# Sixteen row scores at sixteen head positions in a fused attention and mixture-of-experts kernel

## The chip, the core and the metric

The kernel runs on one core of one Trainium2 chip. The metric is the device time of one execution in microseconds (us); less is better. The core has five engines that run their own instruction streams and meet at semaphores: TensorE (PE, with its weight loads shown as PEld), VectorE (DVE), ScalarE (ACT), GpSimd (POOL) and SyncE (SP), which here only issues DMAs.

## The reference

Sixteen sequences of 256 tokens with 128 channels go through two transformer layers with 16 heads of width 8, and then through a mixture of 32 experts. What this document is about is the transformer part:

```
for i in range(2):                                   # layers
    h = layernorm(x, ln1_g[i], ln1_b[i])
    q, k, v = h @ wq[i] + bq[i], h @ wk[i] + bk[i], h @ wv[i] + bv[i]     # 16 heads of 8
    att = softmax(where(allowed, q @ k.T / sqrt(8), -inf))                # 256 x 256 a head
    x = x + (att @ v) @ wo[i] + bo[i]
    h2 = layernorm(x, ln2_g[i], ln2_b[i])
    x = x + gelu(h2 @ w1[i] + b1[i]) @ w2[i] + b2[i]                      # 128 -> 512 -> 128
x = x0 + layernorm(layernorm(x, lnf_g, lnf_b))
```

Behind it come the router, the experts (tokens scattered to 160 places an expert, two products, a silu, a third product), a gather, and a last layernorm with its residual.

## The kernel before

**Items and steps.** An item is one sequence in one layer, 32 in all. The program is a software pipeline over steps: in a step each engine runs its own `step(w)`, and `w` names the item that is at each stage. `w.proj` is being projected to q, k and v, `w.next` has its row maxima taken, `w.cur` has its attention computed, `w.post` gets its attention output and output projection, `w.last` its feed-forward part, and `w.old` and `w.router` the layernorms behind the second layer. Every engine's step is a loop over `j`, the sixteen **head positions**, and the other stages' work is tied to a position by an `if j == ...`. Each engine runs its program in the order in which it is written.

**What stands at a head position.** TensorE makes the transposed scores of head `j` of `w.cur` (`column_blocks`, three matmuls, lines 970 to 972) in one of the two PSUM banks `st_ps`, and ScalarE takes their exponential (line 872) into `probs`. A bank is free again when the exponential of the head two before is done, so TensorE waits for `exp` ahead of the column blocks of each head. The maximum that a softmax needs is folded into those products as extra rows, and has to be known a step earlier. For that TensorE also makes the plain scores of `w.next` (`row_scores`, line 962, two matmuls a head) in one of the two banks `sm_ps`, and VectorE takes the largest value of each row (line 779, 128x512 to 128x2). The row scores of head `h` wait until the maximum of head `h - 2` is taken (semaphore `maxed`).

**The order around the change.** It is written by hand. TensorE makes one head's row scores at positions 0 to 10, at position 10 those of heads 11, 12 and 13 as well, at 11 those of head 14 and at 12 those of head 15; positions 13 to 15 have none. At position 8 the first feed-forward product of `w.last` fills `ma_ps` and `mb_ps` (line 1093). ScalarE takes the gelu of both right behind the exponential of head 8 (line 925), with an activation table loaded ahead of it and the exponential's table loaded again behind it. At position 12 TensorE makes the second feed-forward product (line 1105, which needs all four gelus), at 13 it weighs the values (line 984) and turns the attention output of `w.post` (line 1120, copied to `yT` by ScalarE, line 932), and at 15 it makes the output projection (line 1128), which goes to `ma_ps` too and so waits for `ffn_out`.

VectorE takes the maxima in the order of the heads, with short other work at some positions (statistics of layernorms, the minus-maximum rows at 8 and 10). Behind all sixteen positions stand the feed-forward residual (line 838: `ma_ps` added into `x_inner`, semaphore `ffn_out`), the attention residual (line 845, `attn_out`) and its statistics.

Of the kernel before, what the change touches and what calls it, by code (L numbers as in the profile page):

```python
# [20 lines left out]
ALU = mybir.AluOpType  # L21
# [3 lines left out]
P = 128  # L25
# [101 lines left out]
def _build(nc, ctx, ins, out):  # L127
    def sb(name, shape, dt=F32):
        return ctx.enter_context(nc.sbuf_tensor(name, shape, dt))

    def ps(name, shape, dt=F32):
        return ctx.enter_context(nc.psum_tensor(name, shape, dt))
# [3 lines left out]
    def sem(name):  # L136
        if name not in sems:
            sems[name] = ctx.enter_context(nc.semaphore(name))
        return sems[name]

    def due(value):

        return value > 0
# [8 lines left out]
    XR = sb("x_inner", [P, NT * P])  # L153
# [75 lines left out]
    ma_ps = ps("ma_ps", [P, 512])  # L229
# [4 lines left out]
    def x_of(buf, b):  # L234

        return buf[:, b * 2 * P:(b + 1) * 2 * P]
# [459 lines left out]
    def _(dve):  # L696
# [5 lines left out]
        def aggregate(key, o):  # L702
            dve.wait_ge(sem(f"bn_{key}"), 2 * o + 2)
            for t in range(2):
                dve.bn_aggr(mv[key][:, t, :], bn[key][:, t, :]).then_inc(sem(f"mv_{key}"), 1)  # L705
# [68 lines left out]
        def step(w):  # L774
            for j in range(H):
# [51 lines left out]
                if j == 12 and w.final is not None:  # L827
# [3 lines left out]
                        dve.wait_ge(sem("sub_f2"), f)  # L831
                    stats("f2", fin, None)
                    aggregate("f2", f)
            if w.last is not None:
                e = w.last
                dve.wait_ge(sem("w2_mm"), e.o + 1)
                dve.wait_ge(sem("b2_add"), e.o + 1)
                dve.tensor_tensor(x_of(XR, e.b), ma_ps[:, 0:2 * P], x_of(XR, e.b), ALU.add).then_inc(sem("ffn_out"), 1)  # L838
            if w.pre is not None and w.pre_waits:
                project_stats(w.pre)  # L840
            if w.post is not None:
# [15 lines left out]
        last.then_inc(sem("stack_const"), 1)  # L857

        run_steps(dve, step, -2)
        vector_tail(dve)  # L860

# [83 lines left out]
    def _(pe):  # L945
# [12 lines left out]
        def row_blocks(bank, item, h):  # L958

            rows = slice(0, ROW_MAX)  # L960
            for a in range(2):
                last = pe.matmul(bank[:, a, :], qst[item.p][rows, h, a * P:(a + 1) * P],  # L962
                                 kst[item.p][rows, h, a * P:a * P + T], start=True, stop=True)
            return last

        def column_blocks(bank, item, h):

            rows = slice(0, ROWS)
            q, k = qst[item.p], kst[item.p]
            pe.matmul(bank[:, 0, 0:P], k[rows, h, 0:P], q[rows, h, 0:P], start=True, stop=True)  # L970
            pe.matmul(bank[:, 0, P:T], k[rows, h, T:KW], q[rows, h, P:T], start=True, stop=True)  # L971
            return pe.matmul(bank[:, 1, :], k[rows, h, P:T], q[rows, h, :], start=True, stop=True)  # L972
# [26 lines left out]
        def row_scores(k, h):  # L999

            if h % 8 == 0:
                if due(96 * (k.o + 1)):
                    pe.wait_ge(sem(f"stack_in{h // 8}"), 96 * (k.o + 1))
            if due(16 * k.o + h - 1):
                pe.wait_ge(sem("maxed"), 16 * k.o + h - 1)
            row_blocks(sm_ps[h % 2], k, h).then_inc(sem("sm_mm"), 1)

        def step(w):
            for j in range(H):
                if w.cur is not None:  # L1010
# [8 lines left out]
                    if due(16 * k.o + j - 1):  # L1019
                        pe.wait_ge(sem("exp"), 16 * k.o + j - 1)  # L1020
                    column_blocks(st_ps[j % 2], k, j).then_inc(sem("st_mm"), 1)
                if w.next is not None and j <= 10:
                    row_scores(w.next, j)
                if w.next is not None and j in (10, 11, 12):

                    for h in {10: (11, 12, 13), 11: (14,), 12: (15,)}[j]:
                        row_scores(w.next, h)
                if j == 0 and w.proj is not None:
                    c = w.proj
                    if due(c.o):  # L1030
# [69 lines left out]
                if j == 12 and w.last is not None:  # L1100
                    e = w.last
# [20 lines left out]
                if j == 15 and w.post is not None:  # L1122
# [7 lines left out]
                    last.then_inc(sem("wo_mm"), 1)  # L1130

        run_steps(pe, step)
        tensor_tail(pe)

# [22 lines left out]
```

## Time and profile before

| | before |
|---|---|
| median of 3 runs | 1010.34 us (1009.6 to 1011.45) |
| the profiled execution, its own time | 1007.14 us |
| its span, first to last instruction | 1005.3 us |
| PE busy | 726.2 us (72%) |
| DVE busy | 621.3 us (62%) |
| ACT busy | 580.6 us (58%) |
| mean granted TensorE clock | 0.902 |

The profiled execution is a little shorter than the median of the others. The steps with attention lie between about 60 and 800 us. A busy share is an average over parts of the program with different limits, and a matmul's row is longer than the time after which the next one starts, so busy time alone doesn't tell which engine sets the pace. The granted clock is that of TensorE as the throttle let it run, 1.00 for 2.4 GHz and 0.50 for 1.2 GHz.

### The profile page before, as it was taken

The page shows a single profiled execution, that of the slowest core. Times are in us where ns is not written, and L with a number is a line of the kernel's source. Part 1 is how long each engine was busy: PE and PEld are TensorE (multiplying, and loading weights), DVE is VectorE, ACT ScalarE, POOL GpSimd, SP SyncE. Part 2 cuts the span into 40 slices and gives each one's busy share as a digit, 9 for nine tenths or more (in the row PEclk, how much of TensorE's full clock was granted, in tenths as well). Part 3 has the DMA queues.
Part 4 walks back from the last instruction along what each step waited for, and adds up shares of the span by engine and source line. Part 5 has one row for each costly group of instructions (what it writes and reads, how often), then busy time and mean ns, then how long its engine had stood idle before and what let it go on. Part 6 is the DMA issues. An engine that isn't in the chain of part 4 may idle for free.

```text
span 1005.3 us, 19481 instructions
## 1 busy us (share of the span) xinstructions
PE 726.2 (72%) x6571; PEld 513.5 (51%) x6572; DVE 621.3 (62%) x1776; ACT 580.6 (58%) x1147; POOL 483.4 (48%) x765
## 2 busy tenths in 40 slices
PE   0137897888888989988998888989888764019700
PEld 0114465656566666666666666666565553019600
DVE  0346676757777767787777767878776226304445
ACT  0514576767776667777777777777867522003323
POOL 2123333434555554656565554656453674740074
PEclk9997999999999999999999999999999876558955
DMA  4152245552222222322222222223220000143224
GB/s 106 31 147 70 73 161 156 147 147 74 69 61 76 66 62 61 76 66 62 80 62 61 78 64 66 74 64 81 73 65 27 2 1 0 52 104 82 57 62 105
DMA packets 82723, 74.67 MB, mean 74 GB/s; under 512 B 26048, under 2 KB 70080, under 8 KB 82624
## 3 DMA queue, kind: packets, MB, share of 16 engines
q1 hardware_dynamic: 80576, 69.23, 26.4%
q0 software_dynamic: 2048, 4.20, 1.6%
q8 instruction: 53, 0.87, 0.4%
q14 instruction: 46, 0.38, 0.1%
HBM read 47.38 MB, written 25.23 MB: 72 GB/s over the span
## 4 chain that ended last, share of the span: by engine, by line
PE 51%; DVE 9%; POOL 9%; DMA 8%; issue 8%; ACT 8%; SPq 6%; POOLq 0%; ACTq 0%; DVEq 0%
PE pv_ps L984 10%; PE sm_ps L962 7%; PE ma_ps L1105 6%; DVE maxes L779 4%; PE st_ps L972 4%; POOL xbuf_d L283 3%; PE st_ps L970 3%; POOL probs L288 3%; PE mb_ps L1057 3%; PE sm_ps L515 3%; PE ma_ps L1093 3%; DMA q_stack<-nm_rows 2%; DMA k_stack<-k_parts_d 2%; SPq L550 2%; PE mb_ps L1093 2%
## 5 line engine op out<-in xcount | busy, mean ns | idle before, releaser
L779 DVE TENSOR_REDUCE maxes<-sm_ps 128x2 f32<-128x512 f32 x512 | 336.9, 679 | 75.5 <-PE sm_ps L962 72.8
L872 ACT ACTIVATE probs<-st_ps 128x512 f32<-128x512 f32 x512 | 290.5, 600 | 147.8 <-PE st_ps L972 144.8
L962 PE MATMUL sm_ps<-k_stack,q_stack 113*128 113x256 bf16 x1024 | 196.6, 279 | 60.9 <-DVE maxes L779 40.4
L970 PE MATMUL st_ps<-q_stack,k_stack 116*128 116x128 bf16 x512 | 114.7, 224 | 45.0 <-ACT probs L872 28.5
L962 PEld LDWEIGHTS sm_ps<-k_stack,q_stack 113*128 113x128 bf16 x1024 | 89.0, 98 | 100.9 <-DVE maxes L779 70.2
L984 PE MATMUL pv_ps<-probs,v_pad 128*32 128x256 f32 x2048 | 138.8, 389 | 0.2 <-ACT probs L872 0.2
L972 PE MATMUL st_ps<-q_stack,k_stack 116*128 116x256 bf16 x512 | 138.7, 274 | 0.0
L971 PE MATMUL st_ps<-q_stack,k_stack 116*128 116x128 bf16 x512 | 112.3, 219 | 0.0
L970 PEld LDWEIGHTS st_ps<-q_stack,k_stack 116*128 116x128 bf16 x512 | 50.3, 98 | 88.7 <-ACT probs L872 50.8
L654 POOL TENSOR_TENSOR rest<-qk,parts 128x512 f32<-128x512 f32 x32 | 37.0, 1156 | 114.2 <-ACT parts L909 114.2
L631 POOL TENSOR_TENSOR rs_post<-mv_post,eps_mh 128x2 f32<-128x2 f32 x32 | 6.3, 196 | 177.3 <-DVE mv_post L705 177.3
L1105 PE MATMUL ma_ps<-w,gel 128*128 128x128 f32 x512 | 76.9, 315 | 2.2 <-ACT gel L925 2.2
L984 PEld LDWEIGHTS pv_ps<-probs,v_pad 128*32 128x32 f32 x2048 | 53.7, 110 | 48.2 <-ACT probs L872 13.4
L1105 PEld LDWEIGHTS ma_ps<-w,gel 128*128 128x128 f32 x512 | 74.0, 230 | 4.3 <-ACT gel L925 3.7
L288 POOL DMA_INDIRECT probs<-ybuf_d,slot_out x32 | 30.9, 965 | 69.3 <-issue 69.3
L845 DVE TENSOR_TENSOR x_inner<-ma_ps,x_inner 128x256 f32<-128x256 f32 x32 | 13.6, 425 | 75.7 <-PE ma_ps L1128 75.7
L971 PEld LDWEIGHTS st_ps<-q_stack,k_stack 116*128 116x128 bf16 x512 | 50.9, 99 | 10.4
L404 DVE TENSOR_TENSOR rest<-sm_ps,qk 128x160 f32<-128x160 f32 x32 | 10.4, 326 | 63.6 <-ACT qk L310 63.6
L972 PEld LDWEIGHTS st_ps<-q_stack,k_stack 116*128 116x128 bf16 x512 | 49.7, 97 | 0.0
L925 ACT ACT_TABLE_LOAD x31 | 39.8, 1283 | 15.0 <-PE ma_ps L1093 14.9
L661 POOL TENSOR_TENSOR parts<-rest,parts 128x512 bf16<-128x512 f32 x32 | 37.0, 1156 | 15.4 <-DVE parts L820 15.4
L838 DVE TENSOR_TENSOR x_inner<-ma_ps,x_inner 128x256 f32<-128x256 f32 x32 | 13.6, 425 | 49.1 <-PE ma_ps L1105 49.1
(171 smaller groups left out, 1498.3 us busy)
## 6 DMA issues: line engine op xcount, KB each, us to landing
k_stack<-k_parts_d SPq DMA_DIRECT2D x64, 144.0 KB
q_parts_d<-parts SPq DMA_DIRECT2D x32, 192.0 KB, 2.1
k_parts_d<-parts SPq DMA_DIRECT2D x32, 192.0 KB, 2.6
q_stack<-q_parts_d SPq DMA_DIRECT2D x64, 96.0 KB
k_stack<-k_parts_d SPq DMA_DIRECT2D x64, 96.0 KB
q_stack<-q_parts_d SPq DMA_DIRECT2D x64, 64.0 KB
k_parts_d<-parts SPq DMA_DIRECT2D x32, 96.0 KB, 2.7
k_stack<-k_parts_d SPq DMA_DIRECT2D x64, 48.0 KB
```

What stands on the lines that cost most here:

```text
L288: pool.indirect_dma_start(yg[:, n, :], None, ybuf_d, bass.IndirectOffsetOnAxis(ap=slot_out[:, n:n + 1], axis=0)).then_inc(sem(f"y_in{n // ...
L654: pool.tensor_tensor(rest[:, :], qk32[:, :], parts[:, 0, :], ALU.subtract).then_inc(sem("rest"), 1)
L779: dve.tensor_reduce(maxes[w.next.p][:, j, :], sm_ps[j % 2][:, :, :], AX.X, ALU.max).then_inc(sem("maxed"), 1)
L872: act.activation(probs[:, j % 8, :], st_ps[j % 2][:, :, :].rearrange("p a b -> p (a b)"), ACT.Exp, scale=SCALE).then_inc(sem("exp"), 1)
L925: act.activation(gel[:, c, :], src[:, (c % 2) * T:(c % 2 + 1) * T], ACT.Gelu, bias=cols[:, 7 + c, a.l:a.l + 1]).then_inc(sem("gelu"), 1)
L962: last = pe.matmul(bank[:, a, :], qst[item.p][rows, h, a * P:(a + 1) * P], kst[item.p][rows, h, a * P:a * P + T], start=True, stop=True)
L970: pe.matmul(bank[:, 0, 0:P], k[rows, h, 0:P], q[rows, h, 0:P], start=True, stop=True)
L971: pe.matmul(bank[:, 0, P:T], k[rows, h, T:KW], q[rows, h, P:T], start=True, stop=True)
L972: return pe.matmul(bank[:, 1, :], k[rows, h, P:T], q[rows, h, :], start=True, stop=True)
L984: last = pe.matmul(pv_ps[32 * g:32 * g + 32, s * T:(s + 1) * T], vpad[item.p][:, t, 8 * s + 2 * g + u, :], probs[:, h % 8, t * T:(t + 1) * T],
L1093: last = pe.matmul(bank[:, c * T:(c + 1) * T], w1[a.l][:, (2 * m + c) * P:(2 * m + c + 1) * P], h2T[:, :], start=True, stop=True)
L1105: last = pe.matmul(ma_ps[:, t * P:(t + 1) * P], gel[:, c, t * P:(t + 1) * P], w2[e.l][:, c, :], start=(c == 0), stop=(c == NCH - 1))
```

## The change

Two things. TensorE makes one head's row scores at each of the sixteen positions: heads 11, 12, 13, 14 and 15 go from positions 10, 10, 10, 11 and 12 to their own. VectorE adds the feed-forward residual behind the maximum of head 13 in place of behind that of head 15. The product that the residual reads is made at position 12, and TensorE waits for the residual (`ffn_out`) at position 15, behind the row scores of head 15. No instruction is added or taken away.

```diff
--- before.py
+++ after.py
@@ -831,11 +831,11 @@
                         dve.wait_ge(sem("sub_f2"), f)
                     stats("f2", fin, None)
                     aggregate("f2", f)
-            if w.last is not None:
-                e = w.last
-                dve.wait_ge(sem("w2_mm"), e.o + 1)
-                dve.wait_ge(sem("b2_add"), e.o + 1)
-                dve.tensor_tensor(x_of(XR, e.b), ma_ps[:, 0:2 * P], x_of(XR, e.b), ALU.add).then_inc(sem("ffn_out"), 1)
+                if j == 13 and w.last is not None:
+                    e = w.last
+                    dve.wait_ge(sem("w2_mm"), e.o + 1)
+                    dve.wait_ge(sem("b2_add"), e.o + 1)
+                    dve.tensor_tensor(x_of(XR, e.b), ma_ps[:, 0:2 * P], x_of(XR, e.b), ALU.add).then_inc(sem("ffn_out"), 1)
             if w.pre is not None and w.pre_waits:
                 project_stats(w.pre)
             if w.post is not None:
@@ -1019,12 +1019,8 @@
                     if due(16 * k.o + j - 1):
                         pe.wait_ge(sem("exp"), 16 * k.o + j - 1)
                     column_blocks(st_ps[j % 2], k, j).then_inc(sem("st_mm"), 1)
-                if w.next is not None and j <= 10:
+                if w.next is not None:
                     row_scores(w.next, j)
-                if w.next is not None and j in (10, 11, 12):
-
-                    for h in {10: (11, 12, 13), 11: (14,), 12: (15,)}[j]:
-                        row_scores(w.next, h)
                 if j == 0 and w.proj is not None:
                     c = w.proj
                     if due(c.o):
```

TensorE's program at positions 10 to 12 of one step (in the names, `st_ps` are column blocks, `sm_ps` row scores, `ma_ps<-w21,gel` is the second feed-forward product, which in the first piece follows its last row). Before:

```order
L962 MATMUL sm_ps0<-k_stack0,q_stack0 128x256 x2
L962 MATMUL sm_ps1<-k_stack0,q_stack0 128x256 x2
L962 MATMUL sm_ps0<-k_stack0,q_stack0 128x256 x2
L962 MATMUL sm_ps1<-k_stack0,q_stack0 128x256 x2
L970 MATMUL st_ps1<-q_stack1,k_stack1 128x128
L971 MATMUL st_ps1<-q_stack1,k_stack1 128x128
L972 MATMUL st_ps1<-q_stack1,k_stack1 128x256
L962 MATMUL sm_ps0<-k_stack0,q_stack0 128x256 x2
L970 MATMUL st_ps0<-q_stack1,k_stack1 128x128
L971 MATMUL st_ps0<-q_stack1,k_stack1 128x128
L972 MATMUL st_ps0<-q_stack1,k_stack1 128x256
L962 MATMUL sm_ps1<-k_stack0,q_stack0 128x256 x2
```

and with the change, as far as the same product:

```order
L962 MATMUL sm_ps0<-k_stack0,q_stack0 128x256 x2
L970 MATMUL st_ps1<-q_stack1,k_stack1 128x128
L971 MATMUL st_ps1<-q_stack1,k_stack1 128x128
L972 MATMUL st_ps1<-q_stack1,k_stack1 128x256
L962 MATMUL sm_ps1<-k_stack0,q_stack0 128x256 x2
L970 MATMUL st_ps0<-q_stack1,k_stack1 128x128
L971 MATMUL st_ps0<-q_stack1,k_stack1 128x128
L972 MATMUL st_ps0<-q_stack1,k_stack1 128x256
L962 MATMUL sm_ps0<-k_stack0,q_stack0 128x256 x2
L1101 MATMUL ma_ps<-w21,gel 128x128 x8
```

Three pairs of row scores have left the place between the column blocks of heads 10 and 11, and each of heads 11 and 12 now has its own behind it.

Behind the second feed-forward product, positions 13 to 15, the same step had no row scores before:

```order
L970 MATMUL st_ps1<-q_stack1,k_stack1 128x128
L971 MATMUL st_ps1<-q_stack1,k_stack1 128x128
L972 MATMUL st_ps1<-q_stack1,k_stack1 128x256
L984 MATMUL pv_ps<-probs,v_pad1 32x256 x8
L1120 MATMUL mb_ps<-c_ident,yn 128x128 x2
L970 MATMUL st_ps0<-q_stack1,k_stack1 128x128
L971 MATMUL st_ps0<-q_stack1,k_stack1 128x128
L972 MATMUL st_ps0<-q_stack1,k_stack1 128x256
L970 MATMUL st_ps1<-q_stack1,k_stack1 128x128
L971 MATMUL st_ps1<-q_stack1,k_stack1 128x128
L972 MATMUL st_ps1<-q_stack1,k_stack1 128x256
L1128 MATMUL ma_ps<-wo0,yT 128x128 x2
```

With the change (from the row scores of head 13 on):

```order
L962 MATMUL sm_ps1<-k_stack0,q_stack0 128x256 x2
L984 MATMUL pv_ps<-probs,v_pad1 32x256 x8
L1116 MATMUL mb_ps<-c_ident,yn 128x128 x2
L970 MATMUL st_ps0<-q_stack1,k_stack1 128x128
L971 MATMUL st_ps0<-q_stack1,k_stack1 128x128
L972 MATMUL st_ps0<-q_stack1,k_stack1 128x256
L962 MATMUL sm_ps0<-k_stack0,q_stack0 128x256 x2
L970 MATMUL st_ps1<-q_stack1,k_stack1 128x128
L971 MATMUL st_ps1<-q_stack1,k_stack1 128x128
L972 MATMUL st_ps1<-q_stack1,k_stack1 128x256
L962 MATMUL sm_ps1<-k_stack0,q_stack0 128x256 x2
L1124 MATMUL ma_ps<-wo0,yT 128x128 x2
```

Row scores of heads 13, 14 and 15 have come in behind the column blocks of these heads, ahead of the output projection (line 1128, now 1124).

VectorE at the end of a step (`mv_f2` is the last of the statistics at position 12), before:

```order
L700 BN_STATS bn_f2<-fin 128x6 x2
L705 BN_AGGR mv_f2<-bn_f2 128x2 x2
L779 TENSOR_REDUCE maxes1<-sm_ps1 128x2
L779 TENSOR_REDUCE maxes1<-sm_ps0 128x2
L779 TENSOR_REDUCE maxes1<-sm_ps1 128x2
L838 TENSOR_TENSOR x_inner<-ma_ps,x_inner 128x256
L845 TENSOR_TENSOR x_inner<-ma_ps,x_inner 128x256
```

and with the change:

```order
L700 BN_STATS bn_f2<-fin 128x6 x2
L705 BN_AGGR mv_f2<-bn_f2 128x2 x2
L779 TENSOR_REDUCE maxes1<-sm_ps1 128x2
L838 TENSOR_TENSOR x_inner<-ma_ps,x_inner 128x256
L779 TENSOR_REDUCE maxes1<-sm_ps0 128x2
L779 TENSOR_REDUCE maxes1<-sm_ps1 128x2
L845 TENSOR_TENSOR x_inner<-ma_ps,x_inner 128x256
L700 BN_STATS bn_post<-x_inner 128x6 x2
```

The feed-forward residual (line 838) has moved ahead of the maxima of heads 14 and 15, which now stand directly ahead of the attention residual (line 845).

## Rows read from the trace of the kernel before

**Rows 1.** The page: busy time by engine, share of the span, instructions.
```profile
PE 726.2 (72%) x6571; PEld 513.5 (51%) x6572; DVE 621.3 (62%) x1776; ACT 580.6 (58%) x1147; POOL 483.4 (48%) x765
```

**Rows 2.** Groups by line, 257.08 to 772.79 us (24 steps): busy, mean ns, idle before.
```profile
L779 DVE TENSOR_REDUCE maxes<-sm_ps 128x2 f32<-128x512 f32 x369 | 242.4, 678 | 29.1 <-PE sm_ps L962 27.5
...
L962 PE MATMUL sm_ps<-k_stack,q_stack 113*128 113x256 bf16 x738 | 139.7, 275 | 29.0 <-DVE maxes L779 28.9
```

**Rows 3.** ScalarE in order of time around the gelus of one step.
```profile
680.24 1.28 ACT L925 ACT_TABLE_LOAD   x1 [0.36 <-PE ma_ps L1093]
...
683.12 1.28 ACT L872 ACT_TABLE_LOAD   x1
684.41 2.17 ACT L872 ACTIVATE probs<-st_ps 128x512 f32<-128x512 f32 x4
```

**Rows 4.** TensorE in order of time, positions 10 to 12 of the same step.
```profile
682.46 0.22 PE L970 MATMUL st_ps<-q_stack,k_stack 116*128 116x128 bf16 x1
...
682.68 0.60 PE L962 MATMUL sm_ps<-k_stack,q_stack 113*128 113x256 bf16 x4
683.85 0.39 PE L962 MATMUL sm_ps<-k_stack,q_stack 113*128 113x256 bf16 x2 [0.57 <-DVE maxes L779]
684.58 0.39 PE L962 MATMUL sm_ps<-k_stack,q_stack 113*128 113x256 bf16 x2 [0.33 <-DVE maxes L779]
685.06 0.23 PE L970 MATMUL st_ps<-q_stack,k_stack 116*128 116x128 bf16 x1
...
686.42 0.39 PE L962 MATMUL sm_ps<-k_stack,q_stack 113*128 113x256 bf16 x2 [0.48 <-DVE maxes L779]
686.65 1.95 PE L1105 MATMUL ma_ps<-w,gel 128*128 128x128 f32 x16
```

**Rows 5.** TensorE at position 11 and second feed-forward product, one step later.
```profile
706.98 0.23 PE L970 MATMUL st_ps<-q_stack,k_stack 116*128 116x128 bf16 x1
...
707.92 1.95 PE L1105 MATMUL ma_ps<-w,gel 128*128 128x128 f32 x16
```

**Rows 6.** The chain of waits, end of a step and start of the next (start, us, what).
```profile
690.64 0.12 issue
690.76 0.68 PE ma_ps L1128 x4
...
691.66 0.22 PE sm_ps L962 x2
```

**Rows 7.** Windows of 1.9 us at the second feed-forward product of each step.
```profile
279.29:281.19 1.90, 1.90 (x10) 1.90 (x10) 0.83 (x2) 0.00 (x0) 1.74 (x4) 0.50 0.23 44
...
531.36:533.26 1.90, 1.90 (x11) 1.90 (x10) 0.92 (x2) 0.42 (x1) 0.83 (x2) 0.50 0.32 67
```

**Rows 8.** Windows from one second feed-forward product to the next.
```profile
302.58:326.11 23.53, 21.12 (x194) 15.05 (x193) 17.01 (x48) 16.92 (x33) 12.91 (x22) 0.93 0.29 76
...
707.92:729.82 21.90, 19.49 (x194) 13.46 (x193) 16.42 (x44) 17.08 (x34) 10.02 (x16) 1.00 0.27 69
```

**Rows 9.** TensorE in order of time: three single waits above 2 us between 100 and 800 us.
```profile
157.17 0.22 PE L970 MATMUL st_ps<-q_stack,k_stack 116*128 116x128 bf16 x1 [2.68 <-DMA q_stack<-nm_rows]
...
203.45 0.22 PE L970 MATMUL st_ps<-q_stack,k_stack 116*128 116x128 bf16 x1 [2.91 <-DMA q_stack<-nm_rows]
...
789.85 0.23 PE L970 MATMUL st_ps<-q_stack,k_stack 116*128 116x128 bf16 x1 [2.49 <-ACT probs L872]
```

**Rows 10.** Windows behind these three waits (the last column but two is the clock).
```profile
158.00:160.00 2.00, 2.00 (x16) 1.50 (x19) 1.13 (x6) 1.47 (x2) 0.00 (x0) 1.00 0.01 5
...
203.00:205.00 2.00, 1.55 (x8) 1.32 (x9) 0.70 (x2) 0.60 (x1) 0.00 (x0) 0.67 0.28 68
...
791.00:794.00 3.00, 3.00 (x17) 2.94 (x16) 0.00 (x0) 0.36 (x1) 1.38 (x3) 0.50 0.03 8
```

**Rows 11.** VectorE in order of time: attention residual at the end of a step.
```profile
691.48 0.42 DVE L845 TENSOR_TENSOR x_inner<-ma_ps,x_inner 128x256 f32<-128x256 f32 x1 [2.41 <-PE ma_ps L1128]
```

**Rows 12.** TensorE: first column block of one step, after a wait.
```profile
604.30 0.22 PE L970 MATMUL st_ps<-q_stack,k_stack 116*128 116x128 bf16 x1 [0.45 <-DMA k_stack<-k_parts_d]
```

## The prediction

> **What bounds the kernel now.** The page comes first: TensorE is busy 72% of the span, VectorE 62%, ScalarE 58% [rows 1]. No engine is full, so the pace is set by a ring of them, and the order of time inside one step has to be read. A step of the main stretch takes 21.90 us, measured from one second feed-forward product to the next, or 23.53 us where the granted clock averages 0.93 over it [rows 8]. I take the 24 steps whose second product starts from 257.08 to 772.79 us as that stretch. In them TensorE's row scores idle 28.9 us behind VectorE's maxima, 1.2 us a step [rows 2].
>
> Where that idle time lies is seen at positions 10 to 12 [rows 4]. TensorE starts the column blocks of head 10 at 682.46 and the row scores behind them at 682.68. It then stops twice for VectorE, 0.57 and 0.33 us, and reaches the column blocks of head 11 at 685.06. But those would not have started earlier anyway. ScalarE loads a table at 680.24 for the gelus, loads the other at 683.12, and begins the exponentials again at 684.41 [rows 3]; a row of four takes 2.17 us, the first 0.6 of it, so head 9's ends at 685.0, and head 11 needs it. Up to 685.06 the limit is ScalarE. Behind it TensorE waits 0.48 us more for a maximum ahead of head 15's row scores, and only then, at 686.65, starts the second product: 1.59 us behind head 11's column blocks. One step later VectorE has less to do and the same distance is 0.94 us, from 706.98 to 707.92 [rows 5]. By the same two rows of each step, 21 of the 24 have the long distance and 3 the short one.
>
> **What the change removes.** TensorE no longer asks at positions 11 and 12 for maxima that VectorE has not yet got to. Between head 11's column blocks and the second product stand two pairs of row scores and one of column blocks before and after, so the distance becomes the short one: 1.59 - 0.94 = 0.65 us less in 21 steps, -13.7 us.
>
> **What it adds behind.** Row scores of heads 13, 14 and 15 now follow the second product. One pair holds TensorE 0.22 us in the chain of waits [rows 6], so 3 x 0.22 = 0.66 us in each of 24 steps, +15.8 us. Nothing hides them: from the second product to the end of the step the chain is TensorE alone but for 0.12 us of "issue" ahead of the output projection [rows 6]. That is the wait for the copied attention output, which two more pairs (0.44 us) cover: 24 x 0.12 = -2.9 us. These three come to -0.8 us. So by instructions alone the change is nearly nothing: the pairs leave a stretch in which TensorE waits for ScalarE anyway, and go to one in which it never waits.
>
> **What it leaves open.** The stretch that they leave is the point. TensorE is through with head 10's row scores at 682.46 + 2 x 0.22 = 682.9 and has then nothing until 685.06: one wait of 2.16 us without a single matmul in it, in all 24 steps. Before, three pairs stood in it. The whole idle time up to the second product was 686.65 - 682.46 = 4.19 us less nine groups of 0.22 us, 2.2 us [rows 4], 0.65 us less in the three short steps, and it lay in several pieces between the pairs. TensorE works strictly in order, so nothing else fills it. And this kernel's clock answers to such places. In 8 of the 24 steps the second product ran at a granted clock of 0.50, which is 1.2 GHz, the first at 279.29 and the last at 531.36; [rows 7]; in the others it was 1.00, as over the whole window from 707.92 [rows 8]. All eight are steps of the long distance. A dip costs 23.53 - 21.90 = 1.6 us [rows 8].
>
> The Trainium skill (TensorE: Matmul & The Clock Gate, Terms) prices throttled time at that time multiplied by one minus the clock ratio. For the window of 23.53 us with mean clock 0.93 that is 23.53 x 0.07 = 1.65 us, so the trace agrees; with it the term below would be 16.5 in place of 16 us.
>
> How many steps dip with the change no row shows. The bounds are 8 (as now) and 24 (all). The nearest rows are the three single waits above 2 us between 100 and 800 us, of 2.68, 2.91 and 2.49 us [rows 9]. Behind the second and third the clock fell, 0.67 on the way down and then 0.50; behind the first it stayed at 1.00 [rows 10]. So a lone wait of that kind brings the clock down in two cases of three, a split one of 2.2 us in 8 of 21. Mine is shorter, but it comes in every step, so the clock meets it at every possible moment. I take three steps in four, 18: 10 more than now, 10 x 1.6 = +16 us.
>
> **Small terms.** Some steps start with TensorE waiting for a DMA, as 0.45 us at 604.30 [rows 12]. That transfer is timed from earlier in the step before; a dip in between makes it ready in time: -1 us for the stretch (bounds -1.5 and 0). The steps ahead of 257 us wait more for DMAs, up to 2.91 us [rows 9], and swallow most of what they gain or lose: +2 us for dips there (bounds 0 and 5 x 1.6 = 8).
>
> **The residual on VectorE.** Before, the attention residual was waited for by VectorE itself, 2.41 us idle [rows 11]. Now the maxima of heads 14 and 15 stand ahead of it. One takes 0.68 us [rows 2]. Head 15's row scores end one output projection, 0.68 us [rows 6], ahead of the point where the residual could begin, and heads 14 and 15 come 0.44 us apart while a maximum takes 0.68 us, so VectorE is 0.68 + 0.68 - 0.44 - 0.68 = 0.24 us late. Behind it wait the attention statistics, the next step's first maxima, and so TensorE's row scores from head 2 on, which wait for maxima two heads back. In the steps before no row has TensorE waiting for a maximum at heads 2 to 4, so there is cover; how much, I read as more than 0.24 us, and put the term at nothing. Without that cover it would be 24 x 0.24 = +5.8 us. The feed-forward residual, 0.42 us like the other [rows 11], is done long before TensorE asks at position 15; left where it was, it would have held the output projection up behind head 15's maximum, 0.68 + 0.42 = 1.1 us a step.
>
> **Sum.** -0.8 + 16 - 1 + 2 = +16.2 us on the profiled execution's 1007.14, which gives 1023.3. The median before, 1010.34, stands 3.2 us above that execution, as much as two dips; how many dips the other executions had is not seen, and since the dips are what I forecast, I stay near the profiled one: **1024 us**.
>
> **The rivals.**
> - *As many dips as now.* The sum is then -0.8 us and the time 1006 to 1010 us. For it: steps of the same total idle time dip now in 8 of 21 cases, and the total does not change. Against it: the idle time is drawn together. The same page (A second HAM failure mode) says that frequent short waits between groups of matmuls also make the clock go up and down. By that rule, splitting has bought nothing so far, and this rival holds.
> - *The dips vanish,* the other side. From head 10's column blocks to the second product is 4.19 us now and 4.19 - 0.65 = 3.5 us with the change, so solid work follows sooner. The steps of the short distance never dip in the stretch. If the clock forgives a lone wait of 2.16 us, as it did the one that ended at 157.17, eight dips go: 1007.1 - 0.8 - 8 x 1.6 = 993.5 us. It decides at whether 2.16 us in one piece is more or less to the clock than 2.2 us in four.
> - *Every step dips.* 16 more dips, and 8 us ahead of 257 us: 1007.1 - 0.8 + 25.6 + 8 = 1040 us. For it: all steps are alike in this wait. Against it: one wait of 2.68 us did not bring the clock down.
> - *VectorE late.* With as many dips as now, no cover for the 0.24 us, and the moved residual's 0.42 us in the way of head 14's maximum too: 1006.3 + 24 x 0.66 = 1022 us. Against it is the weighing of values that TensorE does at position 13, in which VectorE finishes both.
>
> **How the numbers follow.** More dips (12 to 22 of the 24): 0.66. Every step: 0.06. VectorE late: 0.04. As many as now: 0.14. No dips: 0.10. What this kernel's measurement can tell from no change is about 0.2%, 2 us. Slower is the first three, 0.76; the fourth lies partly within 0.2% of 1010.3, 0.09, and partly below, 0.05; with the fifth, faster is 0.15. The likeliest case's own range is 12 to 22 dips with the bounds of the small terms: 1012 to 1034. The whole range goes down to 1009 for part of the case without more dips, and up to 1036 for part of the last ones; outside are 0.10 + 0.05 below and some 0.04 above.
>
> **What would show it.** In the profile with the change: the second product starts 0.9 to 1.0 us behind head 11's column blocks in all steps; ahead of those TensorE idles near 2.1 us and ScalarE is named, while the 28.9 us behind the maxima shrink to a few; the "issue" ahead of the output projection is gone; undisturbed steps still take about 21.8 us; and the windows at the second product show 0.50 in some 18 of 24. If they show it in 8 or fewer, the step on the clock is wrong and with it the prediction. If undisturbed steps take over 22.2 us, the step on VectorE is.

## The result and the profile after

| | before | after |
|---|---|---|
| median of the runs shown | 1009.97 us (1005.57 to 1011.45) | 1042.01 us (1035.95 to 1042.84) |
| ratio to before | 1 | 1.031, interval 1.026 to 1.036 |
| the profiled execution, its own time | 1007.14 us | 1041.83 us |
| mean granted TensorE clock | 0.902 | 0.875 |

The change makes the kernel 3.1% slower. The direction was forecast, the size was not: 1024 us with a range to 1036.

First the page of after: busy time, and the granted clock in forty slices of the span. The counts of instructions are those of [rows 1]. TensorE's rows sum to 8 us more and its weight loads to 26 more; a row at the low clock is longer, as the second product below, 3.28 for 1.95 us.

```profile
PE 734.3 (71%) x6571; PEld 539.2 (52%) x6572; DVE 624.1 (60%) x1776; ACT 581.3 (56%) x1147; POOL 484.4 (47%) x765
...
PEclk9988888999999989999999999999989976558955
```

Then the groups by line over the same stretch of 24 second products as in [rows 2], here from 271.76 to 809.47 us. The idle time of TensorE's row scores behind the maxima has gone from 28.9 to 0.2 us. It stands now ahead of the column blocks, 64.4 us with ScalarE's exponential named, and VectorE in turn waits 141 us for row scores.

```profile
L779 DVE TENSOR_REDUCE maxes<-sm_ps 128x2 f32<-128x512 f32 x369 | 246.2, 681 | 141.1 <-PE sm_ps L962 139.8
...
L962 PE MATMUL sm_ps<-k_stack,q_stack 113*128 113x256 bf16 x737 | 145.9, 279 | 0.3 <-DVE maxes L779 0.2
...
L970 PE MATMUL st_ps<-q_stack,k_stack 116*128 116x128 bf16 x368 | 83.1, 226 | 65.4 <-ACT probs L872 64.4 <-DMA k_stack<-k_parts_d 0.7 <-issue 0.2
```

TensorE in order of time, positions 10 to 15 of one step (compare [rows 4]). Between the row scores of head 10 and the column blocks of head 11 nothing is left; the row says 2.00 us idle, and from start to start less one pair it is 317.47 - 315.09 - 0.22 = 2.16 us, as forecast. The second product starts 318.41 - 317.47 = 0.94 us behind them. It takes 3.28 us in place of 1.95: the clock is down. The output projection (line 1124) has no wait ahead of it any more [rows 6].

```profile
315.09 0.38 PE L962 MATMUL sm_ps<-k_stack,q_stack 113*128 113x256 bf16 x2
317.47 0.23 PE L970 MATMUL st_ps<-q_stack,k_stack 116*128 116x128 bf16 x1 [2.00 <-ACT probs L872]
...
318.19 0.38 PE L962 MATMUL sm_ps<-k_stack,q_stack 113*128 113x256 bf16 x2
318.41 3.28 PE L1101 MATMUL ma_ps<-w,gel 128*128 128x128 f32 x16
...
324.30 0.38 PE L962 MATMUL sm_ps<-k_stack,q_stack 113*128 113x256 bf16 x2
324.52 0.61 PE L1124 MATMUL ma_ps<-wo,yT 128*128 128x128 f32 x4
```

VectorE at the end of the same step. The feed-forward residual (line 838) is done early, the maxima of heads 14 and 15 follow, and the attention residual (line 845) starts 325.49 - 324.52 = 0.97 us behind the output projection; in [rows 6] and [rows 11] it is 691.48 - 690.76 = 0.72 us. So it is 0.25 us late, where 0.24 was forecast.

```profile
323.08 0.41 DVE L838 TENSOR_TENSOR x_inner<-ma_ps,x_inner 128x256 f32<-128x256 f32 x1
324.28 1.29 DVE L779 TENSOR_REDUCE maxes<-sm_ps 128x2 f32<-128x512 f32 x2 [0.79 <-PE sm_ps L962]
325.49 0.41 DVE L845 TENSOR_TENSOR x_inner<-ma_ps,x_inner 128x256 f32<-128x256 f32 x1
```

Windows of 1.9 us at the second product (columns as in [rows 7]: us, busy time of the five engines, granted clock, DMA share, GB/s). In 19 of the 24 steps the clock is below 1.00, in five it is not; 8 were below it in the profile of before. Then a whole step with such a dip, 23.50 us, and the whole stretch.

```profile
294.89:296.79 1.90, 1.90 (x11) 1.90 (x10) 1.65 (x6) 0.58 (x2) 0.14 (x1) 0.50 0.20 59
341.91:343.81 1.90, 1.90 (x21) 1.89 (x20) 1.64 (x6) 0.57 (x2) 0.15 (x1) 1.00 0.78 123
...
318.41:341.91 23.50, 20.58 (x195) 15.03 (x194) 17.11 (x48) 16.51 (x34) 13.46 (x22) 0.93 0.28 70
...
271.76:809.47 537.71, 465.74 (x4411) 340.41 (x4411) 389.07 (x1061) 378.79 (x732) 288.42 (x473) 0.94 0.25 64
```

The same stretch of before:

```profile
257.08:772.79 515.71, 461.20 (x4412) 321.61 (x4411) 387.02 (x1061) 379.00 (x732) 287.43 (x473) 0.97 0.25 67
```

So of the 34.7 us between the two profiled executions 22.0 lie in the main stretch, 14.7 ahead of it (its start moved from 257.08 to 271.76), and the end gives 2.0 back. Both kernels were profiled twice more, since the number of dips differs from one execution to the next. The dips of the stretch were 8, 6 and 3 before, 19, 15 and 16 after. Its length was 515.7, 515.8 and 510.9 us before, 537.7, 534.1 and 534.8 after. It began at 257.1, 264.4 and 263.8 us before, at 271.8, 268.8 and 270.9 after: the first profile of before had an early start that the others did not have. On the means the change costs 8.7 us ahead of the stretch and 21.4 in it.

### The profile page after: what moved, and what is told of

It reads as the page before. It is cut to its first block, busy times and chain, and to the rows that moved or that the text cites. A ratio compares the mean times of both kernels' runs of the same rounds, so it can differ in the third digit from the quotient of the medians.

```text
span 1040.0 us, 19481 instructions
## 1 busy us (share of the span) xinstructions
PE 734.3 (71%) x6571; PEld 539.2 (52%) x6572; DVE 624.1 (60%) x1776; ACT 581.3 (56%) x1147; POOL 484.4 (47%) x765
## 4 chain that ended last, share of the span: by engine, by line
PE 41%; ACT 17%; DVE 11%; POOL 9%; issue 9%; DMA 8%; SPq 4%; ACTq 0%; POOLq 0%; DVEq 0%
PE ma_ps L1101 8%; PE pv_ps L984 6%; PE sm_ps L962 6%; DVE maxes L779 4%; ACT L925 4%; ACT probs L872 3%; ACT L872 3%; PE st_ps L970 3%; POOL xbuf_d L283 3%; ACT gel L925 3%; PE mb_ps L1053 3%; PE st_ps L972 3%; DMA k_stack<-k_parts_d 3%; POOL probs L288 3%; PE sm_ps L515 3%
## 5 line engine op out<-in xcount | busy, mean ns | idle before, releaser
L779 DVE TENSOR_REDUCE maxes<-sm_ps 128x2 f32<-128x512 f32 x512 | 341.8, 682 | 224.6 <-PE sm_ps L962 222.4
L962 PE MATMUL sm_ps<-k_stack,q_stack 113*128 113x256 bf16 x1024 | 206.5, 285 | 23.1 <-DMA k_stack<-k_parts_d 20.7
L970 PE MATMUL st_ps<-q_stack,k_stack 116*128 116x128 bf16 x512 | 116.3, 227 | 107.1 <-ACT probs L872 85.6
L972 PE MATMUL st_ps<-q_stack,k_stack 116*128 116x256 bf16 x512 | 143.5, 280 | 0.0
L970 PEld LDWEIGHTS st_ps<-q_stack,k_stack 116*128 116x128 bf16 x512 | 50.9, 99 | 152.6 <-ACT probs L872 107.0
L962 PEld LDWEIGHTS sm_ps<-k_stack,q_stack 113*128 113x128 bf16 x1024 | 100.2, 101 | 40.5 <-DMA k_stack<-k_parts_d 21.7
L971 PE MATMUL st_ps<-q_stack,k_stack 116*128 116x128 bf16 x512 | 114.2, 223 | 0.0
L1101 PE MATMUL ma_ps<-w,gel 128*128 128x128 f32 x512 | 94.8, 364 | 3.1 <-ACT gel L925 3.1
L1101 PEld LDWEIGHTS ma_ps<-w,gel 128*128 128x128 f32 x512 | 92.2, 278 | 5.1 <-ACT gel L925 4.2
L971 PEld LDWEIGHTS st_ps<-q_stack,k_stack 116*128 116x128 bf16 x512 | 51.7, 101 | 11.2
L972 PEld LDWEIGHTS st_ps<-q_stack,k_stack 116*128 116x128 bf16 x512 | 50.7, 99 | 0.0
L908 ACT ACTIVATE qk<-mb_ps,cols 128x256 f32<-128x256 f32 x64 | 30.4, 475 | 26.2 <-PE mb_ps L1053 26.2
L631 POOL TENSOR_TENSOR rs_proj<-mv_proj,eps_mh 128x2 f32<-128x2 f32 x32 | 6.2, 195 | 80.4 <-DVE mv_proj L705 80.4
```

Source lines behind the costliest of these rows:

```text
L779: dve.tensor_reduce(maxes[w.next.p][:, j, :], sm_ps[j % 2][:, :, :], AX.X, ALU.max).then_inc(sem("maxed"), 1)
L1101: last = pe.matmul(ma_ps[:, t * P:(t + 1) * P], gel[:, c, t * P:(t + 1) * P], w2[e.l][:, c, :], start=(c == 0), stop=(c == NCH - 1))
```

## The experiments

**The clock, by filling the wait.** The theory says that TensorE's clock falls for want of work between the row scores of head 10 and the column blocks of head 11. One run puts 30 small matmuls there whose result nobody reads; its rival puts the same 30 behind the row scores of head 13, where TensorE has work anyway (13 for 10 in both lines, and the bank `sm_ps[0]`).

```diff
                     row_scores(w.next, j)
+                if j == 10 and w.next is not None and w.last is not None:
+                    pe.wait_ge(sem("maxed"), 16 * w.next.o + 10)
+                    for _ in range(30):
+                        pe.matmul(sm_ps[1][:, 0, 0:P], identb[:, :], identb[:, :], start=True, stop=True)
```

```profile
287.79 0.39 PE L962 MATMUL sm_ps<-k_stack,q_stack 113*128 113x256 bf16 x2
288.01 1.84 PE L1027 MATMUL sm_ps<-identb 128*128 128x128 bf16 x30
290.17 0.23 PE L970 MATMUL st_ps<-q_stack,k_stack 116*128 116x128 bf16 x1 [0.32 <-ACT probs L872]
```
```profile
268.51:779.03 510.52, 472.44 (x5103) 352.67 (x5102) 389.53 (x1061) 377.90 (x733) 288.59 (x473) 1.00 0.27 68
```

The column blocks of head 11 come as late as ever, 290.17 - 287.79 = 2.38 us behind the last row scores as in after: nothing else about the order changed. The stretch is 27.2 us shorter, for work added. 870 more matmuls in the kernel, 690 of them in the stretch, made it 29 us faster than after.

> The control: the same 30 matmuls in the same steps, but behind head 13's row scores, where TensorE has no wait. Both theories: they cost their own time, 29 x 1.65 = 48 us less what covers them (nothing on TensorE's chain there), so 1080 to 1092 us, and the dips stay at about 19 of 24, since the wait at position 10 is as it was.

Measured: 1063.82 us (1062.09 to 1071.48), ratio 1.051, interval 1.047 to 1.055. The stretch took 556.83 us at a mean clock of 0.98, with 8 dips, not the 19 of after, and so the time fell short of the 1080 us or more that were expected. The filling at this place took away over half of the dips, that in the wait all of them. An undisturbed step takes 23.55 us, the 21.9 and 30 x 0.055. The wait ahead of head 11 is the same 2.00 us, so the wait alone does not fix how many steps dip; the time from one wait to the next, or what stands between, has a part that these runs don't separate.

**How much filling is enough.** The same edit with 4 and with 10 matmuls: what is left of the wait stays one piece, only shorter.

> The changed kernel with 4 constant matmuls (0.22 us) in the ScalarE wait in place of 30: idle time up to the second feed-forward product about 2.0 us in place of 2.23. If the clock answers to the idle time in that stretch step by step, the dips lie between 19 and 0 of 24: some 5 to 15, 1018 to 1036 us. Rival (only a nearly full stretch holds the clock): 17 to 20 dips, 1038 to 1044 us.

> The same with 10 constant matmuls (0.55 us): idle time about 1.7 us, what the kernel before has in its short steps (1.57 us, no dips) and the run with only two heads moved has (1.79 us, one dip). Theory: 0 to 2 dips, 1009 to 1017 us as with 30. Rival (the idle time has to be in pieces): 10 or more dips, 1025 us or more.

Measured: with 4, 1029.84 us (1025.58 to 1037.48), ratio 1.022, interval 1.015 to 1.029, 9 dips. With 10, 1014.47 us (1004.57 to 1016.39), ratio 1.003, interval 0.999 to 1.007, no dip. First the stretch with 4, then with 10:

```profile
269.41:793.20 523.79, 454.97 (x4504) 333.05 (x4503) 389.55 (x1061) 378.40 (x733) 287.98 (x473) 0.97 0.26 66
```
```profile
267.83:779.61 511.78, 448.39 (x4643) 327.52 (x4641) 388.87 (x1061) 377.64 (x733) 287.97 (x473) 1.00 0.27 68
```

The wait ahead of the column blocks of head 11, 2.00 us in after, with 4 and then with 10:

```profile
291.96 0.23 PE L970 MATMUL st_ps<-q_stack,k_stack 116*128 116x128 bf16 x1 [1.77 <-ACT probs L872]
```
```profile
289.44 0.23 PE L970 MATMUL st_ps<-q_stack,k_stack 116*128 116x128 bf16 x1 [1.44 <-ACT probs L872]
```

TensorE's whole idle time from the column blocks of head 10 to the second product of an undisturbed step, counted as in the prediction and with 0.055 us for each small matmul, is 2.22 us in after, 2.00 with 4, 1.67 with 10 and some 0.6 with 30. The dips are 19, 9, 0 and 0.

**Each half of the change alone.** First only the residual at position 13, with the row scores in their old places; then only the row scores, with the residual behind position 15.

```diff
-                if w.next is not None:                       # e4_residual_only
+                if w.next is not None and j <= 10:
                     row_scores(w.next, j)
+                if w.next is not None and j in (10, 11, 12):
+                    for h in {10: (11, 12, 13), 11: (14,), 12: (15,)}[j]:
+                        row_scores(w.next, h)
...
-                if j == 13 and w.last is not None:           # e5_rows_only
...
+            if w.last is not None:
```

> Half of the change: the kernel before with the feed-forward residual taken at position 13, row scores in the old runs. Theory clock (the row scores leaving the ScalarE wait are the whole cost): the residual alone is worth nothing, since VectorE has all maxima by the end of position 12 anyway: 1004 to 1013 us. Rival (the moved residual delays something): over 1018 us.

> The other half: row scores at sixteen positions, the residual left behind the maximum of head 15. TensorE's output projection then waits for head 15's maximum and the residual, about 1.1 us a step (0.68 + 0.42). Theory: the changed kernel's time plus 29 x 1.0 = 29 us, less a part where that wait covers others, 1060 to 1072 us, with the dips as frequent; the statistics of the projection again stand directly behind the residual. Rival (the wait is covered): as the changed kernel, 1036 to 1046 us.

Measured: the residual alone 1011.88 us (1008.42 to 1017.0), ratio 1.003, interval 0.998 to 1.007, 4 dips, stretch 517.60 us: no effect. The row scores alone 1064.81 us (1059.62 to 1068.14), ratio 1.051, interval 1.043 to 1.060, 12 dips where as many as in after were expected: every second product from 297.68 to 775.97 us, and the one at 804.76. TensorE and VectorE at the end of one of its steps:

```profile
327.78 0.71 PE L1124 MATMUL ma_ps<-wo,yT 128*128 128x128 f32 x4 [1.27 <-DVE x_inner L838]
```
```profile
326.11 1.29 DVE L779 TENSOR_REDUCE maxes<-sm_ps 128x2 f32<-128x512 f32 x2 [1.12 <-PE sm_ps L962]
327.31 0.41 DVE L838 TENSOR_TENSOR x_inner<-ma_ps,x_inner 128x256 f32<-128x256 f32 x1
```

The output projection waits 1.27 us for the residual behind the maximum of head 15. The prediction had put that at 1.1. So the residual's move is worth nothing by itself and is needed once the row scores move.

**Two heads late in place of five.** Heads 11 to 13 stay at position 10 and keep breaking up the wait; only 14 and 15 go behind the second product.

```diff
-                    row_scores(w.next, j)
+                    for h in ((j,) if j < 10 else {10: (10, 11, 12, 13), 13: (14,), 14: (15,)}.get(j, ())):
+                        row_scores(w.next, h)
```

> The changed kernel, but with heads 11, 12 and 13 in a run at position 10 as before; only heads 14 and 15 move, to positions 13 and 14. The three pairs stand in the ScalarE wait again, which is then broken into pieces under 0.9 us, and no maximum is waited for ahead of the second feed-forward product. Theory clock: distance from head 11's column blocks to the second product about 0.7 us in place of 1.59, 2 x 0.22 us added behind, 0.12 us of issue hidden: -0.5 us in the 21 steps, and few dips (total idle under 2 us): 0 to 6 of 24, so 995 to 1006 us. Rival (moved row scores cost whatever they leave): 1015 us or more.

Measured: 1004.13 us (999.9 to 1009.34), ratio 0.992, interval 0.988 to 0.996, one dip. TensorE, positions 10 to 12, and the stretch:

```profile
284.48 0.60 PE L962 MATMUL sm_ps<-k_stack,q_stack 113*128 113x256 bf16 x4
285.65 0.39 PE L962 MATMUL sm_ps<-k_stack,q_stack 113*128 113x256 bf16 x2 [0.57 <-DVE maxes L779]
286.37 0.39 PE L962 MATMUL sm_ps<-k_stack,q_stack 113*128 113x256 bf16 x2 [0.33 <-DVE maxes L779]
286.86 0.23 PE L970 MATMUL st_ps<-q_stack,k_stack 116*128 116x128 bf16 x1
...
287.58 1.95 PE L1103 MATMUL ma_ps<-w,gel 128*128 128x128 f32 x16
```
```profile
265.89:770.44 504.55, 448.25 (x4414) 312.04 (x4412) 393.91 (x1061) 377.91 (x732) 287.78 (x472) 1.00 0.27 68
```

The product comes 0.72 us behind head 11's column blocks, the idle time is 1.79 us (in [rows 4] 2.2), an undisturbed step is 21.27 us. The pairs in the wait cost nothing there and hold the clock.

**The first steps.** The row scores in their old places in the steps where `w.next` is item 7 or earlier.

```diff
-                if w.next is not None:
+                if w.next is not None and w.next.o > 7:
                     row_scores(w.next, j)
+                if w.next is not None and w.next.o <= 7 and j <= 12:
+                    for h in ((j,) if j < 10 else {10: (10, 11, 12, 13), 11: (14,), 12: (15,)}[j]):
+                        row_scores(w.next, h)
```

> The changed kernel with the old runs of row scores (11 to 13 at position 10, 14 at 11, 15 at 12) for the first eight items only; later items as changed. Theory early (the pace of the first steps is a loop through the DMAs; finishing a step early makes the next reads collide with the last ones and leaves TensorE waiting 4 to 5 us, which throttles the next step's start): the second feed-forward product of item 7's step comes back from 271.8 us to some 258 to 262, the whole to 1028 to 1033 us. Rival (the early loss comes from elsewhere, such as the moved residual): 1038 to 1043 us.

Measured: 1029.15 us (1028.26 to 1032.7), ratio 1.018, interval 1.014 to 1.022. The stretch begins at 262.8 us (270.5 in the mean of after), where 258 to 262 were expected, and takes 533.5. So the early cost comes from the row scores. The first second product stands at 147.7 us in the mean of the three profiles of after and at 143.4 in that of before: 4.3 of the 8.7 us lie ahead of it, the rest in the five steps up to the stretch. One place where the first part arises is the start of the step in which item 2 has its attention. TensorE's first row there in after, the windows from there to the next wait of that step, and the same two of a second profile of before:

```profile
129.24 0.26 PE L970 MATMUL st_ps<-q_stack,k_stack 116*128 116x128 bf16 x1 [4.45 <-DMA k_stack<-k_parts_d]
```
```profile
129.24:138.13 8.89, 8.07 (x56) 5.50 (x56) 4.18 (x11) 5.29 (x13) 0.58 (x2) 0.71 0.05 19
```
```profile
128.24 0.22 PE L970 MATMUL st_ps<-q_stack,k_stack 116*128 116x128 bf16 x1 [0.96 <-DMA q_stack<-nm_rows]
```
```profile
128.24:134.71 6.47, 5.65 (x56) 4.23 (x57) 5.08 (x14) 5.18 (x13) 3.25 (x6) 1.00 0.31 76
```

The wait for the stacks is longer, and behind it the clock is down: 8.89 us in place of 6.47 for the same 56 matmuls. In e2_early_runs the wait is 0.79 us and the clock 1.00. A fill of the wait at position 10 doesn't reach this place: e1_fill_gap and e11_fill_10 begin the stretch at 268.5 and 267.8 us, without one dip at a product before it. Each of the three profiles of after has three such dips there, those of before have none.

One guess for the longer wait was that reads for a later head, released by column blocks that now come earlier, are ahead of the small transfers that TensorE waits for. They were held back by one head in items 2 to 7:

```diff
+            if g == 1 and 2 <= item.o <= 7:
+                sp.wait_ge(sem("st_mm"), 16 * item.o - 15)
+            elif due(16 * item.o - 32 + 8 * g + 8):
-            if due(16 * item.o - 32 + 8 * g + 8):
                 sp.wait_ge(sem("st_mm"), 16 * item.o - 32 + 8 * g + 8)
```

> The changed kernel with the second half of each stack read (items 2 to 7 only) issued one column block later, after the first one of the step rather than after the last one of the step before. Theory collision (those reads run beside the transfer of the maxima that the first column block waits for, since the step before ends early): the waits of 5.4 and 4.5 us at the start of the steps of items 1 and 2 fall by about 1 us each, and item 7's second product comes from 271.8 to 265 to 269 us; the whole 1035 to 1040 us. Rival (no collision; the loop itself is that long): unchanged within the spread, 1036 to 1046 us.

Measured: 1034.87 us (1032.27 to 1038.03), ratio 1.025, interval 1.019 to 1.033. The waits at the start of the attention of items 1 and 2 are 4.66 and 3.30 us (5.38 and 4.45 in after), and the clock is down behind the second all the same. Both waits are shorter than in any of the three profiles of after (5.38 to 6.33 and 4.45 to 5.50), so the reads are a part of them, not the whole. What that is worth in time is not clear: the stretch begins at 267.8 us, 1 us ahead of the earliest of after, and the executions overlap with those of after.

**Statistics behind position 15.** In two steps, one early and one late, `project_stats(w.pre)` waits for the feed-forward residual of the same sequence and stands behind all sixteen positions. It was moved directly behind the residual.

```diff
-            if w.pre is not None and w.pre_waits:
-                project_stats(w.pre)
+                    if w.pre is not None and w.pre_waits:     # behind the residual, at j == 13
+                        project_stats(w.pre)
```

> The changed kernel with the statistics for the projection in the two steps that wait for a residual taken directly behind that residual at position 13, not behind the maximum of head 15. Theory stats: the 3.2 us wait of TensorE for the projected input at 769 us goes down to under 1 us, and the dip behind it goes: the time falls by 4 to 6 us, 1035 to 1038 us. Rival (the late step of 28.7 us is late for another reason): no change, 1041 to 1043 us.

Measured: 1031.96 us (1028.65 to 1037.0), ratio 1.019, interval 1.015 to 1.023, 19 dips as in after. VectorE in after, at the end of the late one of the two steps: the statistics (line 700) wait behind the maxima of heads 14 and 15.

```profile
763.63 0.41 DVE L838 TENSOR_TENSOR x_inner<-ma_ps,x_inner 128x256 f32<-128x256 f32 x1
764.83 1.29 DVE L779 TENSOR_REDUCE maxes<-sm_ps 128x2 f32<-128x512 f32 x2 [0.79 <-PE sm_ps L962]
766.04 0.47 DVE L700 BATCH_NORM_STATS2 bn_proj<-x_inner 128x6 f32<-128x128 f32 x2
```

TensorE needs their result (`hn`). First its row in after, then in before, then in e3_stats_13:

```profile
769.33 0.66 PE L1030 MATMUL mb_ps<-c_ident,hn 128*128 128x128 f32 x2 [3.20 <-POOL hn L641]
```
```profile
735.57 0.41 PE L1034 MATMUL mb_ps<-c_ident,hn 128*128 128x128 f32 x2 [0.51 <-POOL hn L641]
```
```profile
766.24 0.41 PE L1030 MATMUL mb_ps<-c_ident,hn 128*128 128x128 f32 x2 [1.26 <-POOL hn L641]
```

The wait goes from 0.51 to 3.20 us, and the matmuls behind it run at the low clock (0.66 for 0.41 us). With equal dips the stretch of e3_stats_13 is 537.71 - 534.16 = 3.6 us shorter than that of after. The wait is still 1.26 us, not under 1, but the matmul behind it is back at 0.41 us. The median is 10 us below that of after, more than the 4 to 6 expected. The profiled execution is the slowest of the four, 4.8 us below the profiled one of after; what made the others faster their profiles would have to show.

**All remedies together, and the best order.** e7_together joins e1_fill_gap (for items above 7), e2_early_runs and e3_stats_13. e9_two_late_tuned takes the order of e6_two_late for items above 7, the old one up to 7, and e3_stats_13.

> The changed kernel with three things together: old runs of row scores for the first eight items, 30 constant matmuls in the ScalarE wait from then on, and the projection's statistics directly behind the residual. If the extra time of the change is the sum of early steps, dips and that late step, it goes down by all of them: 1042 less 13 (measured for the first), less 19 x 1.6 = 30 for the dips, less 4: 993 to 1002 us, below both kernels. Rival (they overlap): not below 1008 us.

> The order of the run before in which only heads 14 and 15 move (to positions 13 and 14), with the old runs kept for the first eight items and the projection's statistics of the two waiting steps directly behind the residual. Theory: that order's 1004.1 us less 3 us for the late step and less up to 4 us at the start: 996 to 1003 us, the fastest. Rival (both repairs matter only where the steps are longer, as in the changed kernel): 1002 to 1007 us.

Measured: e7_together 1005.66 us (1000.83 to 1008.58), ratio 0.994, interval 0.990 to 0.997, no dips. That is above the 993 to 1002 expected of it: the remedies do not add up in full. e9_two_late_tuned 998.7 us (993.4 to 1006.29), ratio 0.989, interval 0.983 to 0.994, no dips; the stretch is the shortest of all. It is faster than before and after.

```profile
266.41:770.49 504.08, 447.15 (x4413) 310.91 (x4411) 395.78 (x1061) 377.56 (x732) 287.92 (x472) 1.00 0.28 69
```

**Both kernels again, unchanged.** For the scatter of the dips; their numbers are in the section above.

> The kernel before once more, for its profile. In the first one the second feed-forward product of item 7's step started at 257.1 us; in the changed kernel at 271.8. Theory early (the change costs 10 us and more in the first steps): again 255 to 260 us. Rival (the first profile had a lucky start, and the first steps vary from run to run with their DMAs): 262 us or more, with the dips as before, some 6 to 10 of 24.

> The kernel before a third time; the same two expectations as for the second.

> The changed kernel once more, for its profile. The second feed-forward product of item 7's step started at 271.8 us in its first profile, and at 257.1, 264.4 and 263.8 us in three of the kernel before. Theory early: the change costs the first steps 5 to 9 us, so 267 to 273 us again, with dips and a wait for the projected input in them. Rival (the spread of the first steps covers it): 262 to 266 us. Dips 17 to 20 of 24 by both.

> The changed kernel a third time; the same expectations as for the second.

Measured: 1010.93 and 1005.16 us for before, 1034.31 and 1038.18 for after, one run each. The starts of the stretch in before, 264.4 and 263.8 us, are those of the rival: the first profile's was early. In after they are in the range expected of the change, the dips (15 and 16) below it.

## Why the prediction was right or wrong

- *The distance to the second product* (-13.7 us): right. In undisturbed steps it is 0.94 us, and the 28.9 us behind the maxima are 0.2.
- *Three pairs behind the product and the hidden issue* (+15.8 and -2.9): right by the sum. An undisturbed step of the changed kernel takes 21.9 us, 21.87 in e1_fill_gap, as it did before.
- *The wait in one piece and the clock* (+16): the mechanism is shown, since filling that wait takes every dip away and the same filling at position 13 leaves 8. The forecast was 18 of 24 dips and 10 more than before; seen were 19 and 11 more in the first pair, and on the means of three profiles 16.7 less 5.7, 11 too. At 1.6 us that is 17.6. That 18 came so close is partly luck: it was taken from three waits elsewhere, and single profiles of after show 15 to 19. The Trainium skill (TensorE: Matmul & The Clock Gate, Terms) prices a throttled time at that time multiplied by one minus the clock ratio, which for the 23.50 us at 0.93 gives 1.65; the trace agrees again. The prediction set one piece against several. At about equal idle time, 2.2 us, before in pieces has 3 to 8 dips and after in one piece 15 to 19, which fits it, though the two orders differ in more than that. What the fills add is that the amount counts as well: one unbroken wait, shortened to 2.00 us in all, gives 9 dips and at 1.67 none. No run breaks the wait up with everything else left as in after.
- *The residual on VectorE* (nothing): right, 0.25 us late and without cost, and e4_residual_only shows the move itself as free.
- *The small term of the main stretch* (-1): not seen. The -0.8 of the first three terms, 17.6 us of dips and the late step below, 5.1, come to 21.9 where 22.0 were measured.
- *The first steps* (+2, bounds 0 and 8): this is the term that was mis-sized. It is 8.7 us on the means, and 14.7 between the first profiles of before and after. The sentence that failed is that these steps swallow most of what they gain or lose. They don't. Dips at a product are the smaller part: the stretch of e1_fill_gap, with none ahead of it, still begins 6.8 us later than the mean of before. In its place the runs show that the stacks come late at the start of the first steps, and that the clock falls behind that wait (0.71 over 8.89 us in after). How the 6.8 us divide between this and the steps behind it was not measured.
- *A term that was missing.* The rare steps with the statistics behind position 15 were not costed. The late one takes 28.66 us (from one second product to the next, 758.97 to 787.63) against 21.94 before; less its dip of 1.6 that is 5.1 us. Of it e3_stats_13 takes back 3.6. The same wait appears in the early step, 0.83 us at 156.67 (2.44 and 1.96 in the other two profiles of after, none in those of before), and is a part of the loss of the first steps.

Together: 16.2 forecast, 1.6 more for dips, 6.7 more for the first steps, 5.1 for the late step and 1 for the small term make 30.6 us; the means of the three profiled executions of each kernel, 1038.1 and 1007.7, lie 30.4 apart. The other 4 us of the first pair are of the size of the early start of the first profile of before (4.6 us ahead of the mean), which is nothing that the change did.

Open stays why the stacks come late in the first steps: on the means of three profiles the two waits grew from 2.8 and 1.1 us to 5.9 and 4.8, and with the reads held back they were 4.66 and 3.30 in one profile. Open too is why the steps of 23.55 us in e1_fill_late, and those of e5_rows_only, dip less often than those of after with the same wait.

## What to carry to other kernels

Idle time of an engine that costs nothing may still hold something, here TensorE's clock: ahead of moving independent matmuls out of a wait, look at how long TensorE then stands idle there, in all and in one piece, and move only those whose waits sit on the path (two of five here, which gave 1% where the five cost 3%). If none can stay, cheap matmuls of constants do the same. When work is moved to the end of a loop, look for what stands behind the loop in rare steps only and give it a cost. Profile the kernel before more than once if its clock varies.

## What was not expected of the hardware

Dummy matmuls made the kernel faster: ten of them, some 0.6 us of the wait of a step, bring it from 1042 to 1014 us. The step from many dips to none is narrow, 19, 9 and 0 of 24 for 2.22, 2.00 and 1.67 us of idle time a step. And longer steps with the same wait dipped less, 8 of 24 at 23.55 us against 19 at 21.9, and in a pattern: in e5_rows_only, at 23.6 to 24.4 us, nearly all dips were two steps apart, and in e1_fill_late four of them (326.47, 445.71, 565.45 and 684.70 us) five steps.
